# Banded layers from a timetable of eight places per tile, and a moved copy and moved sums in 16-head attention

## What was changed

In the 16-head attention ScalarE's copy to `oT` moves between the two exponentials of its body, and the sum into `att` goes to Pool for all groups but the last, with a new semaphore. In the banded layers a tile has eight places instead of four, each piece of work has its own place, per-half work too, and each engine's list is emitted in another order within a slot. The masks are a step of their own, the output rows always use bank 7, and there are other numbers of idle matmuls.

```diff
+        s_att = signal("s_att")
-        TILE = 4
-        PROJECT = -2 * TILE
-        TURN = PROJECT + 5
-        PROBS = 2
-        WEIGH = TILE
-        OUTPUT = TILE + 2
-        HALF_START = (2 * TILE + 3, 4 * TILE + 3)
-        HALF_FF = (HALF_START[0] + 2, HALF_START[1] + 2)
-        LEAD, LATE = 1 - PROJECT, -3
-        LAST = HALF_FF[1] + 6
-        LAYER_SLOTS = 28
+        TILE = 8
+        AT = dict(project_k=-19, project_q=-16, project_v=-12, turn_k=-8, turn_q=-8, mask=-7, scores=-6, probs0=2,
+                  probs1=4, weigh=7, output=8,
+                  squares_k=-14, squares_q=-13, values=-2, copy_k=-5, copy_q=-4, exps0=-1, exps1=1, copy_probs0=6,
+                  copy_probs1=6, heads=9,
+                  rotate_k=-17, sums=-15, rotate_q=-14, scale_k=-13, max0=-6, max1=-2, sum0=-1, sum1=1, added=7,
+                  norm_k=-15, rows_q=-14, norm_q=-12, norm0=-3, norm1=-2)
+        HALF_AT = dict(turn_rows=(-20, -4), shift=(16, 43), turn_normed=(25, 51), up0=(26, 54), up1=(30, 56),
+                       up2=(32, 57), down0=(36, 59), down1=(44, 63), down2=(45, 63),
+                       copy_rows=(-21, 1), copy_normed=(27, 49), gelu0=(30, 57), gelu1=(39, 60), gelu2=(43, 62),
+                       moments=(18, 36), normed=(20, 44), hid0=(26, 53), hid1=(28, 54), hid2=(35, 56),
+                       bias=(34, 51), rows=(37, 62), last_moments=(52, 63), last_normed=(52, 66), last_added=(57, 79),
+                       rstd=(18, 38), last_rstd=(61, 79))
+        LAYER_SLOTS = 67
+        FIRST, LAST = -21, 80
...
+        def tile_at(n, op):
+            t, r = divmod(n - AT[op], TILE)
+            return t if r == 0 and 0 <= t < T else None
+        def half_at(n, op):
+            return HALF_AT[op].index(n) if n in HALF_AT[op] else None
...
+            for g in range(G - 1):
+                pool.wait_ge(s_onrm, 2 * g + 2)
+                first, second = (o_nrm[:, i, :, :].rearrange("p (t j) d -> p t (j d)", t=T) for i in range(2))
+                pool.tensor_tensor(att[:, :, 32 * g:32 * g + 32], first, second, ALU.add).then_inc(s_att, 1)
...
                 for i in range(2):
                     m = 2 * e + i
+                    if i == 1 and done is not None:
+                        weighed(done)
                     act.wait_ge(s_sps, m + 1)
...
+                done = s - 1 if r == 4 and s >= 1 else None
                 if 0 <= e < EXPS:
-                    exps(e)
+                    exps(e, done)
+                elif done is not None:
+                    weighed(done)
                 if r == 0 and 0 <= s < STEPS:
                     shifts(s)
-                if r == 4 and s >= 1:
-                    act.wait_ge(s_pv, 8 * s)
-                    if s >= 2:
-                        act.wait_ge(s_ops, s - 1)
-                    act.copy(oT[:, :], ps[:, 6, :]).then_inc(s_oT, 1)
...
                 dve.wait_ge(s_ops, s + 1)
+                if s >= 2 and a == 0:
+                    dve.wait_ge(s_att, g)
...
-                dve.drain()
-                if a == 1:
+                if a == 1 and g == G - 1:
+                    dve.drain()
...
+            dve.wait_ge(s_att, G - 1)
             rows_ready(T)
...
-            def local_scores(l, t):
+            def local_masks(l, t):
                 if l or t:
                     pe.wait_ge(l_exp, 2 * (l * T + t))
+                if l and not t:
+                    pe.wait_ge(f_hid, chunk_no(l - 1, 1, 2) + 1)
                 masked = band[:, 0 if t else 1, :].unsqueeze(1).to_broadcast([P, PAIRS, P])
                 for e in range(2):
                     pe.matmul(ps[:, 3 + e, :].rearrange("p (a c) -> p a c", a=PAIRS), ident_bf[:, :], masked,
                               start=True, stop=False, skip_group_check=True)
+            def local_scores(l, t):
                 pe.wait_ge(l_qT, l * T + t + 1)
                 pe.wait_ge(l_kT, l * T + t + 1)
...
             def turn_probs(l, t, e):
-                pe.wait_ge(l_pn, half_no(l, t, e))
                 if t + 1 < T:
                     pe.wait_ge((l_kT, l_qT)[e], l * T + t + 2)
+                if e == 0:
+                    stir(5, 1)
+                pe.wait_ge(l_pn, half_no(l, t, e))
...
                 if t >= 1:
-                    pe.wait_ge(l_o if wo_bank(t - 1) != 7 else l_res, l * T + t)
+                    pe.wait_ge(l_res, l * T + t)
...
                 pe.wait_ge(l_o, l * T + t + 1)
-                if t == 0:
-                    pe.wait_ge(l_kread, l * T + T)
-                elif wo_bank(t) == wo_bank(t - 1):
-                    pe.wait_ge(l_res, l * T + t)
                 for a in range(PAIRS):
-                    last = pe.matmul(ps[:, wo_bank(t), 0:D], l_oT[:, a, :], wo_sb[:, l, a, :],
+                    last = pe.matmul(ps[:, 7, 0:D], l_oT[:, a, :], wo_sb[:, l, a, :],
...
                     pe.wait_ge(s_cols, turn_no(l, 0, t // 2))
                     project(l, t, 1)
+                    if l == 0 and n < AT["mask"]:
+                        stir(4, 4)
...
-                if l == 0 and n < 0:
-                    stir(4, 2)
```

More of the change, by code:

```diff
@@ L380, in timetable, with half_norm_no, last_norm_no @@
         def timetable():
[L382 to L395, removed]
+            return [(l, s - l * LAYER_SLOTS) for s in range(FIRST, (LAYERS - 1) * LAYER_SLOTS + LAST)
+                    for l in range(LAYERS) if FIRST <= s - l * LAYER_SLOTS < LAST]
+        def tile_at(n, op):
+            t, r = divmod(n - AT[op], TILE)
             return t if r == 0 and 0 <= t < T else None
+        def half_at(n, op):
+            return HALF_AT[op].index(n) if n in HALF_AT[op] else None
         def half_no(l, t, e):
             return 2 * (l * T + t) + e + 1
-        def wo_bank(t):
-            return 1 if t < 2 else 7
+        def half_norm_no(l, h):
+            return 5 + 2 * l + h
+        def last_norm_no(h):
+            return 5 + 2 * LAYERS + h
         def turn_no(l, what, h):
@@ L567, in _ @@
             for l, n in timetable():
[L568 to L572, removed]
+                t = tile_at(n, "norm_k")
                 if t is not None:
                     inverse_norms(l, t, 1)
-                t = tile_in(n, PROJECT + 3)
+                t = tile_at(n, "rows_q")
+                if t is not None:
+                    q_rows(l, t)
+                t = tile_at(n, "norm_q")
                 if t is not None:
                     inverse_norms(l, t, 0)
-                t = tile_in(n, PROJECT + 4)
+                t = tile_at(n, "norm0")
                 if t is not None:
[L580 to L584, removed]
+                    norm_probs(l, t, 0)
+                t = tile_at(n, "norm1")
+                if t is not None:
+                    norm_probs(l, t, 1)
+                h = half_at(n, "rstd")
+                if h is not None:
+                    rstd(half_norm_no(l, h), 2)
+                h = half_at(n, "last_rstd")
+                if h is not None and l == LAYERS - 1:
+                    rstd(last_norm_no(h), 2)
         @block.scalar
@@ L652, in shifts, with weighed, exps @@
                 act.copy(q_exp[:, s % 2, :], ps[:, 7, :]).then_inc(s_shift, 1)
-            def exps(e):
+            def weighed(s):
+                act.wait_ge(s_pv, 8 * (s + 1))
+                if s >= 1:
+                    act.wait_ge(s_ops, s)
+                act.copy(oT[:, :], ps[:, 6, :]).then_inc(s_oT, 1)
+            def exps(e, done=None):
                 w, jp = divmod(e, 2)
@@ L727, in squares @@
                     act.wait_ge(l_ss, i - 1)
-                for j, c in enumerate((1, 0)):
-                    act.wait_ge(l_qkv, 3 * (i - 1) + j + 1)
-                    act.activation(sq[:, c, :], ps[:, c, :], ACT.Square).then_inc(l_sq, 1)
+                act.wait_ge(l_qkv, 3 * (i - 1) + (2, 1)[c])
+                act.activation(sq[:, c, :], ps[:, c, :], ACT.Square).then_inc(l_sq, 1)
             def values(l, t):
@@ L772, in heads_out @@
                 act.copy(l_oT[:, :, :].rearrange("p a n -> p (a n)"), ps[:, 7, :]).then_inc(l_o, 1)
+            columns_late(0, 0)
+            columns_late(0, 1)
             for l, n in timetable():
-                t = tile_in(n, TURN + 1)
+                t = tile_at(n, "values")
+                if t is not None:
+                    values(l, t)
+                t = tile_at(n, "squares_q")
+                if t is not None:
+                    squares(l, t, 0)
+                h = half_at(n, "copy_rows")
+                if h is not None and l >= 1:
+                    columns_late(l, h)
+                t = tile_at(n, "copy_probs0")
+                if t is not None:
+                    turned_probs(l, t, 0)
+                t = tile_at(n, "heads")
+                if t is not None:
+                    heads_out(l, t)
+                t = tile_at(n, "exps1")
+                if t is not None:
+                    exps(l, t, 1)
+                    if t == T - 1:
```

(184 more changed lines are left out.)

4 lines of the change are left out of this document (2 added, 2 removed).

## The program it belongs to

```python
# 1: linear attention with sigmoid branches    2: two-of-16 expert layer and a shared one
# 3: 16 heads of width 8, two key sets
scores   = einsum('bhqd,bhkd->bhqk', q, k)  / sqrt(8);  out_std = softmax(scores)   @ v
scores_p = einsum('bhqd,bhkd->bhqk', q, kp) / sqrt(8);  out_p   = softmax(scores_p) @ v
out = (alpha * out_std + (1 - alpha) * out_p) @ W_O.T
# 4: two banded layers, 8 heads of width 64, window 64
def _layer(x, ...):
    q, k, v = split(shift_token(x) @ wqkv, 3)
    q, k = rotary_xpos(l2norm(q) * qs, l2norm(k) * ksc)
    x = x + local_attention(q, k, v) @ wo          # each window of 64 sees itself and the one before
    h = layernorm(shift_token(x)) @ w1 + b1
    a, g = split(h, 2)
    return x + (a * gelu(g)) @ w2 + b2
```

## The kernel as it stood

| what | value |
|---|---|
| median of 3 runs | 369.24 us (367.92 to 369.9) |
| the profiled execution, its own time | 368.12 us |
| its span on the slowest core; spans of all cores | 366.6 us; 362.9 to 366.6 us |
| busy over the span: TensorE, VectorE, ScalarE, Pool | 83%, 63%, 48%, 25% |
| 16-head attention, first weighing of the chain to the last output transposed | about 106 to 201 us |
| banded layers, first transposition to the end | about 212 to 366.6 us |
| first and fourth score block of layer 0 begin (L1533) | 226.2 and 262.4 us |
| first and fourth score block of layer 1 begin | 295.4 and 329.4 us |
| VectorE's operations of the eight tiles in the banded layers, summed | 78.3 us |
| one exponential of 128 x 512 (L663), mean | 598 ns |

### One profiled run, no edit

One profiled execution on the slowest core, in us unless ns is written; L12 is line 12 of the kernel. 1 busy time (PEld: TensorE's weight loads), 2 busy tenths in 40 slices (PEclk: granted clock), 3 DMA queues, 4 the chain that ended last, 5 costly groups with the idle time before them and its releaser, 6 DMA issues.

```text
span 366.6 us, 6038 instructions; the slowest of 8 cores (362.9 to 366.6 us)
## 1 busy us (share of the span) xinstructions
PE 303.2 (83%) x2231; PEld 168.6 (46%) x2231; DVE 232.1 (63%) x627; ACT 177.6 (48%) x357; POOL 93.3 (25%) x98
## 2 busy tenths in 40 slices
PE   0898889999999999999999978575878967776882
PEld 0674445534444444444433434344756634455642
DVE  3832753386898888898800578868334985765333
ACT  1633042114088778877875034665263661766210
POOL 1712257080000000000000117536220566263000
PEclk9999999999999999999999999899689996997867
DMA  7994000001320000000000011100000111000000
GB/s 200 309 323 162 0 1 3 1 0 34 105 79 0 3 0 2 2 0 3 2 0 2 1 25 34 29 2 16 2 0 2 29 29 31 14 2 2 1 14 15
DMA packets 7085, 13.53 MB, mean 37 GB/s; under 512 B 1952, under 2 KB 3104, under 8 KB 6928
## 3 DMA queue, kind: packets, MB, share of 16 engines
q1 hardware_dynamic: 6624, 12.58, 12.1%
q10 hardware_dynamic: 432, 0.57, 0.5%
HBM read 9.08 MB, written 0.26 MB: 25 GB/s over the span
## 4 chain that ended last, share of the span: by engine, by line
PE 56%; DVE 14%; ACT 10%; issue 10%; DVEq 4%; POOL 2%; POOLq 2%; DMA 1%; ACTq 0%
PE ps L1412 9%; PE ps L1374 7%; PE ps L1235 7%; PE ps L1400 4%; ACT l_p L765 4%; PE ps L1504 3%; PE ps L1599 3%; PE ps L1573 3%; PE ps L1319 3%; PE ps L1545 2%; PE ps L1533 2%; PE ps L1332 2%; POOLq L479 2%; PE ps L1421 1%; ACT arena L663 1%
## 5 line engine op out<-in xcount | busy, mean ns | idle before, releaser
L1000 DVE TENSOR_REDUCE mx<-ps 128x1 fp32r<-128x512 f32 x128 | 80.7, 686 | 12.0 <-PE ps L1374 11.7
L663 ACT ACTIVATE arena<-ps 128x512 f32<-128x512 f32 x128 | 69.7, 598 | 18.8 <-PE ps L1400 17.0
L1235 PE MATMUL ps<-calm 128*128 128x512 bf16 x223 | 61.0, 392 | 0.7 <-DVE ln_ve L830 0.7
L516 POOL TENSOR_TENSOR ln_rs<-ln_ve,small 128x2 f32<-128x2 f32 (+1 forms) x10 | 8.3, 825 | 182.8 <-DVE ln_ve L830 136.3
L1412 PE MATMUL ps<-arena,v_aug 128*32 128x256 f32 x512 | 40.3, 390 | 3.2 <-ACT oT L694 3.2
L765 ACT ACTIVATE l_p<-ps,l_nb,l_sc 128x128 f32<-128x128 f32 x64 | 23.4, 468 | 25.3 <-DVE l_nb L1135 25.2
L1235 PEld LDWEIGHTS ps<-calm 128*128 128x128 bf16 x223 | 19.9, 102 | 30.0 <-issue 12.8
L1374 PE MATMUL ps<-kk,q_max 32*128 32x512 f32 x128 | 33.2, 494 | 0.0
L548 POOL TENSOR_TENSOR rn<-ssq,small 128x8 f32<-128x8 f32 x16 | 26.0, 1641 | 20.8 <-DVE ssq L1090 20.8
L1504 PE MATMUL ps<-wqkv_sb,hT 128*128 128x512 f32 x48 | 27.0, 648 | 3.2 <-ACT hT L705 1.8
L1400 PE MATMUL ps<-q_exp,kk 32*128 32x512 f32 x128 | 27.3, 407 | 0.0
(11 more groups left out here) (240 smaller groups left out, 507.6 us busy)
## 6 DMA issues: line engine op xcount, KB each, us to landing
arena<-x SPq DMA_DIRECT2D x4, 448.0 KB, 9.5
arena<-arena SPq DMA_DIRECT2D x14, 128.0 KB, 2.3
wqkv_sb<-wqkv SPq DMA_DIRECT2D x1, 1536.0 KB, 16.2
kk<-near SPq DMA_DIRECT2D x14, 64.0 KB, 2.1
fw_sb<-fw SPq DMA_DIRECT2D x1, 682.0 KB, 15.4
wa_sb<-ew_a SPq DMA_DIRECT2D x1, 640.0 KB, 10.0
wd_sb<-ew_d SPq DMA_DIRECT2D x1, 640.0 KB, 12.0
arena<-c_rot SPq DMA_DIRECT2D x1, 512.0 KB, 11.4
```

What stands on the lines that cost most here:

```text
L663: act.activation(prob[:, w % 3, 2 * jp + i, :], ps[:, exp_bank(m), :], ACT.Exp, scale=HD ** -0.5).then_inc(s_exp, 1)
L1000: dve.tensor_reduce(mx[:, s % 2, qt, c:c + 1], ps[:, 3 + n % 3, :], AX.X, ALU.max, negate=True).then_inc(s_amax, 1)
L1235: pe.matmul(ps[:, bank, :], calm[:, 0:P], calm[:, :], start=True, stop=True)
```

## Timing with the edit

Change in run time: -6.2%.

| | before | changed |
|---|---|---|
| median time | 368.58 us (4 runs, 367.62 to 369.9) | 346.33 us (346.27 to 371.31, 4 runs) |
| ratio of the times, 95% interval | 1 | 0.938 (0.934 to 0.942) |
| profiled execution, its own time | 368.12 us | 346.36 us |
| its span on the slowest core | 366.6 us | 344.8 us |

One of the four runs of the changed kernel (371.31 us) had one die at a lower granted clock and is left out of the ratio. The kernel is 6.2% faster, about 23 us by this ratio (the two medians stand 22.3 us apart); the forecast was 359 us and no less than 349.

A forecast was written before the change was run, and what follows sets the result against it. The prediction took TensorE as full in the attention and waits of strictly ordered engines as the bound in the banded layers. Terms of 2 + 6 + 2 = 10 us took 369 to 359 us, range 349 to 368.

The forecast's parts named there:

- The copy one exponential earlier and three sums on Pool: 16-head attention: copy to oT about 0.6 us earlier and three of four group sums moved off VectorE give 2 us.
- No engine was to be full in the banded layers: Banded layers: TensorE and VectorE busy about 24 of 36 and 35 us; time lies in waits of strictly ordered engines.
- The two waits that were named: Banded layers: ScalarE waits 25.2 us for the shift of an exponential, VectorE 8.3 us for scores.
- the floor of the interval between score blocks: Banded layers: VectorE's 9.8 us per tile, 10.4 with drains, leaves about 1.3 us per tile, 8 in six intervals; 6 taken.
- Between the layers and in the tail: Stretches at a granted clock of 0.75: added idle matmuls and denser work give 2 us; last half's 15 us chain stays.
- a side term: The clock, counted only between the layers and in the tail, within the 2 us from idle matmuls and denser work.
- a late transposition stopped TensorE's whole list: Slower case, banded layers: a late transposition of probabilities ahead of another tile's work stops TensorE; 377 us, chance of slower 0.10.
- the single output bank made the weighing wait: Same slower case: weighing waits for VectorE's addition, 1 us more in each of eight tiles, nothing gained at the attention; 377 us.

## Afterwards

### Why the kernel became 23 us faster and the prediction stopped at 10

The main cause of the 6.2% is the order in which TensorE's list has the pieces of two neighbouring tiles. Before, the next tile's scores stood behind the second transposition of the present tile's probabilities, so they waited for its row sum on VectorE and its product on Pool; VectorE and ScalarE then waited for the scores. Now the scores stand between the two transpositions. With that one move undone in the changed kernel the time was 361.7 us against 346.3: 15.6 us lost, 12.0 of them between the score blocks. That is more than the 9.2 us that these intervals had gained, so it shows that the move is necessary, and is not its share of the gain. The same move alone in the old kernel, with a weighing moved behind projections, gave 4 us of 369. It made the first two intervals of each layer as short as they are now (39.2 us in sum, where it was 48.8, and 41.0 in the changed kernel), and lost 4.3 us again in the third ones. So this move shortens the intervals, and the rest of the new order keeps that to the end of a layer; which part of the rest does it was not tested.

The Trainium skill, page "PSUM — Partial Sum Buffer", section "Engine vs sequencer instructions", says that the queues of ScalarE, VectorE and GpSimd are strictly first in, first out, and that TensorE's matmuls start and complete in program order, while a weight load can overlap matmuls in flight. The trace agrees: before, the second tile's queries and keys were in place at 233.8 us, when their last copy ended, and yet its scores began at 239.4 us, behind the transposition that waited 2.44 us for Pool.

The second cause is the parting of the pairs, worth 8.4 us by the run that put both maxima together and both groups of exponentials together (354.7 us), a part of it by the clock. It acts mostly in the last tile of each layer, where no other tile hides a latency. There the copy of the third tile's output stood on ScalarE behind eight exponentials (2.9 us) and the load of Gelu's table (1.28 us), and held up TensorE, then VectorE, and so the row sum of the tile that ends the layer. The third is small: without the idle matmuls the changed kernel took 348.8 us, 2.3 us more. The losses of single reversals overlap and are not to be added, and the places of the feed-forward pieces, the masks and the projections were not undone by themselves.

Point by point:

- The copy one exponential earlier and three sums on Pool were to give 2 us in the 16-head attention. This held as a stage: the copies to oT went from 12.32 to 12.0 us apart, the stage from 80.9 to 79.2 us, and TensorE's wait of 3.2 us for oT is gone. With this part alone put back the kernel took 350.8 us, 3.6 us more; of that, about 2 us are the stage, and about 2 us more are a fall of the clock in layer 0 on the slowest core, which is not explained.
- No engine was to be full in the banded layers, and the time was to be in the waits of engines that go through their lists. This was right. The two waits that were named, ScalarE's for the shift of an exponential and VectorE's for scores, fell from 25.2 to 9.2 us and from 8.3 to 1.6 us.
- VectorE's work of a tile, 9.8 us and 0.6 us for drains, was taken as the floor of the interval between score blocks, which left at most 8 us in six intervals, of which 6 were taken. This term was mis-sized: the intervals gave 9.2 us (6.2 and 3.0), more than the supposed most. No row shows the 0.6 us, and the floor did not hold. A tile's whole work does not lie between the first and the fourth scores, as the rotations of the first tiles come ahead of them. VectorE was busy 24.3 us of the 36 there before, 8.1 us per interval, and 25.0 us of 30.0 now, 8.3 per interval of 10.0.
- Between the layers and in the tail the added idle matmuls and the denser work were to give 2 us: this is the step that failed. The tail of the prediction, at a clock of 0.75, is the stretch from 330 us on, so it begins with layer 1's fourth scores, and what lies between the layers begins with those of layer 0. These two stretches gave 10.5 us, not 2. Of that, 8.2 us are the last tile of each layer, from its scores to its output rows, which fell from 15.9 to 12.0 us in layer 0 and from 16.3 to 12.0 in layer 1; what lies behind gave 0.2 and 2.1 us. The last tile had no term of its own: the prediction had named the parting of the pairs and priced it only where tiles overlap. The fill ahead of the first scores gave 1.4 us more, which was not counted either.
- The clock was taken for a side term. The granted clock was 0.72 to 0.9 in much of the old banded part and is 1.00 in nearly all of the new. In the run with the scores behind both transpositions the last tile had the changed kernel's order and took 14.2 and 14.3 us on the slowest core, at 0.72 in most of it, against 12.0 at 1.00. On another core of the same execution the same tile took 12.0 us at 1.00. So the lower clock costs about 2.2 us in a last tile. It fell behind waits of TensorE, but a wait does not decide it alone: both of these cores had waited 1.96 to 1.98 us for the same copy. The Trainium skill, page "TensorE: Matmul & The Clock Gate", section "HAM oscillation — how this bites in real kernels", describes a kernel in which waits for data put TensorE back at half clock, so that the next matmuls start slow. The trace agrees for a longer wait, with 2.08 us for eight output matmuls behind a wait of 3.64 us against 1.16 us for the same eight.
- It was to end slower if a late transposition stopped TensorE's whole list and the single output bank made the weighing wait. This did not happen, because the new list takes the scores out from behind the late transposition. Over the banded layers TensorE's transpositions of probabilities wait 6.8 us for Pool, where it was 10.9. The single output bank made no wait that shows: VectorE waits for the output matmuls 2.0 us in all, where it was 12.9.

The waits shorten the intervals at full clock too. With the scores behind both transpositions the first interval of layer 1 took 13.7 us at 1.00, where the changed kernel has 10.7 us at 1.00. In the old order with an idle matmul per tile (369.8 us in all), core 1 had the first two intervals of layer 1 at 1.00, and they took 11.6 and 11.5 us against 10.7 and 10.4. What stays open is the share of the clock in the other intervals, and in the sum: no run had the old order at full clock throughout.

### What to carry to other kernels

Where engines go through fixed lists, look at what stands directly ahead of the piece that feeds the most engines: if it waits for a long chain (here VectorE, then Pool) that the piece doesn't need, exchange the two. Price a reordering in two places, the distance between tiles and the latency of the last tile before a dependent stage; with four tiles to a layer the second was as large (8.2 and 9.2 us). A floor made of one engine's work per tile doesn't hold for a short pipeline whose first tiles do part of that work ahead of it, and a wait removed from TensorE can pay again in its clock. Read more than the slowest core: two cores that run the same pieces at different clocks tell what the clock costs.

### What the runs showed of the hardware

- ScalarE's table load took 1283 ns in every trace, and nothing more showed around it. In the changed kernel the last exponential ended at 319.61 us, the load ran from 319.63 and the next activation began at 320.93. The Trainium skill, page "ScalarE: Activation LUTs", section "What ACT_TABLE_LOAD costs", gives the same 1283 ns and a drain of about 1380 ns with it, 2.66 us for a switch; the load agrees, and no drain of that length shows here, so the measured 1.3 us decides for this kernel.
- What idle matmuls did depended on the order around them. One ahead of each tile's first transposition changed nothing in the old order (ratio 1.0005, 0.9986 to 1.0025), with the clock still at 0.78 and 0.72 in the last tiles; together with those in the fill they were worth 2.3 us in the new one.
- The same program had different clocks on different cores of one execution. With the pairs together, the last tile of a layer took 14.9 us at a mean clock of 0.89 on one core and 16.1 us at 0.79 on another.
